# A one-core transformer block with routed experts: its loops written out, its gate turned round in the array

## The chip, the cores and the metric

The kernel runs on one core of a Trainium2 chip. The time is the device time of one execution in microseconds, lower is better. Each engine (TensorE for matmuls, VectorE, ScalarE, GpSimd, and SyncE, which issues transfers) has its own stream of instructions, and semaphores tie the streams together. In the rows PE is TensorE's matmul, PEld its weight load, DVE VectorE, ACT ScalarE, POOL GpSimd and SP SyncE.

## What is computed

Sixteen sequences of 1024 tokens with 256 features pass through an embedding, attention with 16 heads, and a layer of 16 experts of which each token uses two:

```python
h = table[tokens] + bias
h = h + attention(layernorm(h))
h = h + ffn(layernorm(h))

# attention
qkv = x @ w_qkv.T + b_qkv                    # 16 heads of 16 features
attn = softmax(q @ k.T * 16 ** -0.5)         # 1024 x 1024 for each head
out = (attn @ v) @ w_out.T + b_out

# ffn: tokens of all sequences together
logits = xf @ gate_w.T                       # 16 experts: the gate
top_vals, sel = top_k(sigmoid(logits), 2)
weights = top_vals / (top_vals.sum(-1) + 1e-6)
rank = how many earlier choices fell on the same expert
valid = rank < capacity                      # capacity 2560
padded[sel * capacity + rank] = x            # where valid
y = gelu(padded @ w1[e]) @ w2[e]             # for each expert
out = sum over the two choices of weight * y
```

## The kernel before

It has two parts, one after the other, each a block of five engine programs.

**The windows.** `attention_and_routing` works in windows of `WIN` = 128 steps t, windows 0 to 15 for the sixteen sequences and one more at either end: window -1 prepares the first sequence, and window 16 ends the routing of the last sequence. At each step TensorE makes, in row halves of the array, two blocks of scores from which the row maxima are taken (`scores_for_max`, L779, read by VectorE at L618), `LEAD` = 42 steps ahead, and two blocks of transposed scores less the maximum (`scores_less_max`, L785, read by ScalarE's exponential at L470). At each odd step it multiplies four heads of probabilities by the values, four matmuls side by side in the four column quarters (L806, eight records, since an fp32 matmul has two). So the starts of successive L806 groups cut a window into 64 pairs of steps, and I call each the pair of its even step.

**The order of the small work.** A table written by hand (`QK_AT`, `OT_AT`, `V_AT`, `X2_AT`, `GATE_AT`, `RANK_AT`, ...) gives an even step to each small piece: projections of queries and keys ("qk", L711), of values ("v"), transposes ("x2_turn" is that of the second layernorm, L695), the output product, the gate and the ranks. All of them write the one bank `m_ps`, so before each TensorE waits until the piece before it has been read (`taken`). ScalarE or VectorE reads it one step later. The first piece of a window stands at step 0, and the gate at step 96, with qk at 98, 100, 102 and 104.

**The gate.** For sixteen (token tile, feature half) pairs L745 loads a 128x128 piece of `turned` as weights and streams 16 columns of `gw`. ScalarE's exponential (L511) reads the result, VectorE's `choose_experts` follows at steps 98 to 106, the ranks are at step 108 (L754), and at steps 114 and 126 GpSimd sends the rows of the first and then of the second choice to DRAM, eight indirect DMAs each (L442). Between the two VectorE writes the second weight into `xn2`, at step 124, once the first eight have landed (L656).

**The rings.** Each kind of score block goes round three PSUM banks. `RING` is made for the 64 blocks of a group of 32 steps: bank i mod 3, but the last block takes bank 1, so that the next group can begin at bank 0 again. So the last block of each group has to wait for the block two before it and not three, and so has the second block of the next group.

**The loops.** `windows` writes windows -1 and 0 out, runs windows 1 to 14 in a hardware loop (`Fori`) on each engine (SyncE writes one more out), and writes out 15 and 16. That makes 13 jumps back. In the loop the values that semaphores are waited for come from registers, which instructions at L118 work out. The experts' part does the same with pairs of experts: 0 and 7 are written out, 1 to 6 are a loop with five jumps back.

Of the kernel before, what the change touches and what calls it, by code (L numbers as in the profile page):

```python
# [5 lines left out]
P = 128  # L6
# [36 lines left out]
RING = tuple(i % 3 for i in range(SC - 1)) + (1,)  # L43
# [5 lines left out]
QK_AT = (0, 32, 64, 98)  # L49
OT_AT = (8, 40, 72, 106)  # L50
ON_AT = (10, 12, 14, 16)
V_AT = ((18, 22, 42, 44), (78, 80, 82, 110))
# [3 lines left out]
GATE_AT, RANK_AT = 96, 108  # L56
# [8 lines left out]
SEND_AT = (114, 126)  # L65


def table_of_small_work():
# [19 lines left out]
    put(GATE_AT, "gate", -4, 0)  # L88
# [12 lines left out]
def bank_user_before(i):  # L101

    return max(k for k in range(i - SC, i) if RING[k % SC] == RING[i])


def is_int(x):
    return isinstance(x, int)


def wait(eng, sem, value, begun=None):  # L110

    if not is_int(value) or value > 0:
        if begun is not None and not is_int(value):
            value = eng.to_reg(value)
            eng.wait_ge(begun, 1)
        eng.wait_ge(sem, value)  # L118


def attention_and_routing(nc, begun, dram, NB, CAP):
# [5 lines left out]
    with ctx:  # L127
# [17 lines left out]
        gw = sb("gw", [P, CC, E_])  # L145
# [33 lines left out]
        xn2 = sb("xn2", [P, NT, ROW])  # L179
        gate_e = sb("gate_e", [P, NT, E_])  # L180
# [13 lines left out]
        begun_mark = sb("begun_mark", [P, 1])  # L194
# [59 lines left out]
        gate_mm = sem("gate_mm")  # L254
        gate_s = sem("gate_s")
# [15 lines left out]
        def taken(work, w):  # L271
# [5 lines left out]
                "x_turn": (xT_s, b * 4 + part + 1), "x2_turn": (x2T_s, b * 4 + part + 1), "gate": (gate_s, b + 1),  # L277
# [19 lines left out]
        with nc.Block() as block:  # L297

            @block.sync
            def _(sp):  # L300
# [5 lines left out]
                def window(w, flags):  # L306
                    prv, cur, nxt = flags
                    for t in range(WIN):
                        g, o = t // STEPS, t % STEPS
                        if t == 0 and nxt:  # L310

                            wait(sp, emb_in, (w + 1) * 16 * NT, begun)
                            sp.dma_start(tok[:, :], dram["tok"][w + 1]).then_inc(tok_in, 16)
                        if is_int(w) and 0 <= w < 2:
# [8 lines left out]
                        if t == QK_AT[g] + 8 and here(flags, g + 2):  # L323
                            u, gb, b = w * G + g + 2, (g + 2) % G, w + (g + 2) // G
                            if is_int(w) and w < 0:
                                sp.wait_ge(ones_s, PAIR * G)
# [795 lines left out]
```

## Time and profile before

| | |
|---|---|
| median of three runs | 4778.97 us (4776.32 to 4788.12) |
| profiled execution, device time | 4785.39 us |
| its span | 4783.7 us |
| PE busy | 4425.6 us, 93% |
| DVE busy | 3475.9 us, 73% |
| ACT busy | 2976.9 us, 62% |
| POOL busy | 1598.5 us, 33% |
| mean granted TensorE clock | 0.957 |
| window 12, in the loop | 227.52 us |
| window 0, written out, with no routing | 204.90 us |
| one pair of experts | 120.97 us |

The profiled execution took 1.7 us more than its span. The windows fill the first 3695 us and the experts start at about 3785. A stretch of the trace is written A:B in us from the start of the span; a row of stretches gives the length, then the busy time of each engine with the number of its instructions, then the granted TensorE clock (1.00 is 2.4 GHz and 0.50 is 1.2 GHz; between them is a stretch with some of both), the DMA share and GB/s.

### The profile page before, as it was taken

How to read it: one execution, taken by the hardware profiler on the slowest of the kernel's cores; microseconds unless marked ns; L12 is line 12 of the kernel's file. 1: busy time of each engine (PE TensorE's matmuls, PEld its weight loads, DVE VectorE, ACT ScalarE, POOL GpSimd, SP SyncE). 2: the span in 40 equal slices, each digit the busy share in tenths (PEclk: the TensorE clock that was granted, in tenths of full speed). 3: DMA queues.
4: the chain of work that ended last, by engine and by line, in shares of the span. 5: the costliest groups of instructions: out<-in, count | busy, mean ns of one | idle time of the engine just before them, and what ended most of it. 6: DMA issues, size and time to landing. Idle time of an engine off the chain costs nothing. (4 is left out here: it accounts for less than half of the span.)

```text
span 4783.7 us, 92664 instructions
## 1 busy us (share of the span) xinstructions
PE 4425.6 (93%) x26836; PEld 2267.2 (47%) x26836; DVE 3475.9 (73%) x6763; ACT 2976.9 (62%) x5602; POOL 1598.5 (33%) x1209
## 2 busy tenths in 40 slices
PE   5999999999999999999999999999998599999998
PEld 2333333333333333333333333333333499999997
DVE  5888888888888887878887888888882355555553
ACT  0677676777777776767776777777775144444443
POOL 2212323232323223232323231323202255555555
PEclk7999999999999999999999999999996699999999
DMA  2777323222322222233222222322220255555554
GB/s 47 169 159 153 55 37 55 37 46 37 48 40 38 38 37 40 39 49 44 38 37 38 37 38 37 46 41 38 37 28 10 55 104 106 103 106 105 104 106 67
DMA packets 224126, 293.07 MB, mean 61 GB/s; under 512 B 36880, under 2 KB 189200, under 8 KB 223632
## 3 DMA queue, kind: packets, MB, share of 16 engines
q1 hardware_dynamic: 159120, 222.84, 25.6%
q0 software_dynamic: 64512, 64.16, 9.7%
q8 instruction: 247, 4.05, 0.4%
q14 instruction: 247, 2.02, 0.2%
HBM read 77.22 MB, written 135.33 MB: 44 GB/s over the span
## 5 line engine op out<-in xcount | busy, mean ns | idle before, releaser
L618 DVE TENSOR_REDUCE half_max<-s_ps 128x1 f32<-128x512 f32 x4096 | 2611.3, 684 | 634.8 <-PE s_ps L779 621.3
L470 ACT ACTIVATE probs<-s_ps 128x512 f32<-128x512 f32 x4096 | 2217.7, 598 | 997.3 <-PE s_ps L785 971.5
L779 PE MATMUL s_ps<-k_stack,q_stack 48*128 48x512 f32 x4096 | 1569.3, 463 | 76.6 <-DVE half_max L618 63.7
L785 PE MATMUL s_ps<-q_stack,k_stack 50*128 50x512 f32 x4096 | 1571.4, 461 | 40.7 <-issue 36.3
L785 PEld LDWEIGHTS s_ps<-q_stack,k_stack 50*128 50x128 f32 x4096 | 649.2, 189 | 1271.1 <-ACT probs L470 1093.0
L806 PE MATMUL o_ps<-probs,v_sb 128*32 128x512 f32 x8192 | 1125.1, 622 | 0.0
L779 PEld LDWEIGHTS s_ps<-k_stack,q_stack 48*128 48x128 f32 x4096 | 637.4, 190 | 191.0 <-DVE half_max L618 175.7
L904 POOL DMA_INDIRECT out_rows<-y,token_of x320 | 531.8, 1662 | 462.5 <-DVE y L984 238.8
L400 POOL TENSOR_TENSOR qk_part<-qk_full,qk_part 128x512 fp32r<-128x512 f32 x128 | 163.0, 1274 | 1565.3 <-ACT qk_part L487 1565.3
L949 ACT ACTIVATE hid_full<-hid_ps 128x512 f32<-128x512 f32 x320 | 191.6, 599 | 542.8 <-PE hid_ps L1024 542.8
L1036 PE MATMUL y_ps<-w,hid 128*128 128x256 f32 x3840 | 479.5, 285 | 0.0
L1036 PEld LDWEIGHTS y_ps<-w,hid 128*128 128x128 f32 x3840 | 465.3, 192 | 0.1
L1024 PE MATMUL hid_ps<-rowsT,w 128*128 128x512 f32 x1920 | 454.3, 392 | 5.0 <-DVE rowsT L971 5.0
L993 DVE TENSOR_TENSOR hid<-hid_full,hid 128x512 fp32r<-128x512 f32 x320 | 218.8, 691 | 257.3 <-ACT hid L950 257.3
L1024 PEld LDWEIGHTS hid_ps<-rowsT,w 128*128 128x128 f32 x1920 | 357.9, 189 | 77.0 <-issue 2.9
L442 POOL DMA_INDIRECT slot_rows<-xn,slot_at x256 | 251.8, 983 | 405.1 <-DVE xn L599 220.0
L711 PE MATMUL m_ps<-xnT,wqk 128*128 128x512 f32 x512 | 315.2, 701 | 36.1 <-ACT qk_part L487 28.5
L806 PEld LDWEIGHTS o_ps<-probs,v_sb 128*32 128x32 f32 x8192 | 163.1, 109 | 349.4 <-issue 232.4
L984 DVE TENSOR_TENSOR y<-y_ps,weight_of 128x512 f32<-128x512 f32 x160 | 110.7, 692 | 196.9 <-PE y_ps L1036 193.2
L950 ACT ACTIVATE hid<-hid_ps 128x512 fp32r<-128x512 f32 x320 | 189.9, 593 | 0.0
L380 POOL TENSOR_SCALAR var_sb<-mv 128x8 f32<-128x8 f32 x32 | 8.1, 252 | 535.5 <-DVE mv L530 535.5
L719 PE MATMUL m_ps<-wv,xnT 128*128 128x128 f32 x1024 | 149.2, 289 | 24.0 <-DVE o_n L670 16.5
(106 smaller groups left out, 3000.0 us busy)
## 6 DMA issues: line engine op xcount, KB each, us to landing
q_stack<-qk_part SPq DMA_DIRECT2D x384, 128.0 KB, 6.1
k_stack<-qk_part SPq DMA_DIRECT2D x384, 128.0 KB, 6.5
slot_rows<-empty SPq DMA_DIRECT2D x80, 516.0 KB, 8.9
rows<-slot_rows SPq DMA_DIRECT2D x80, 516.0 KB, 4.3
out_rows<-h SPq DMA_DIRECT2D x16, 1024.0 KB, 8.7
w_raw<-in_w SPq DMA_DIRECT2D x32, 512.0 KB, 6.3
out_rows<-y,token_of POOLq DMA_INDIRECT x320, 3.9
slot_rows<-xn,slot_at POOLq DMA_INDIRECT x256
```

What stands on the lines that cost most here:

```text
L442: pool.indirect_dma_start(dram["slots"], bass.IndirectOffsetOnAxis(ap=slot_at[:, n, k:k + 1], axis=0), xn2[:, n, :], None, bounds_check=SL ...
L470: act.activation(probs[(t // 2) % 2][:, 2 * hp + i, :], s2_ps[:, RING[2 * o + i], :], ACT.Exp, scale=HD ** -0.5).then_inc(exp_s, 1)
L618: dve.tensor_reduce(half_max[:, at, step % 2:step % 2 + 1], s1_ps[:, RING[2 * step + i], :], AX.X, ALU.max).then_inc(s1_max, 1)
L711: last = pe.matmul(m_ps[:, :], wqk[:, c, gb, :], xnT[:, c, 512 * half:512 * half + 512], start=(c == 0), stop=(c == CC - 1))
L779: pe.matmul(s1_ps[:, RING[2 * step + i], :], q_stack[gb][at:at + KQ, pair * N + n * P:pair * N + n * P + P], k_stack[gb][at:at + KQ, cols: ...
L785: pe.matmul(s2_ps[:, RING[2 * o + r], :], k_stack[g][at:at + KS, hp * N + mt * P:hp * N + mt * P + P], q_stack[g][at:at + KS, cols:cols + ...
L806: last = pe.matmul(o_ps[32 * hh:32 * hh + 32, :], v_sb[:, g, mt, hh, :], probs[lp % 2][:, hh, :], start=(mt == 0), stop=(mt == NT - 1))
L904: pool.indirect_dma_start(dram["out_rows"], bass.IndirectOffsetOnAxis(ap=token_of[:, k % TE, n:n + 1], axis=0), y[k % 2][:, n, :], None, c ...
L949: act.activation(hid_full[k % 2][:, f, :], hid_ps[:, f, 0:ST], ACT.Gelu).then_inc(gelu_s, 1)
L993: dve.tensor_tensor(hid[k % 2][LO][:, f, :], hid_full[k % 2][:, f, :], hid[k % 2][HI][:, f, :].bitcast(F32), ALU.subtract).then_inc(hid_lo, 1)
L1024: last = pe.matmul(hid_ps[:, f, 0:ST], w1[e_par][a][:, c, f * P:(f + 1) * P], rowsT[par][b][:, c, :], start=((c, a, b) == terms[0]), stop= ...
L1036: last = pe.matmul(y_ps[:, q, (n % 2) * C:(n % 2) * C + C], hid[par][a][:, f, n * P:(n + 1) * P], w2[e_par][b][:, f, :], start=((f, a, b) ...
```

## The change

1. `windows` and `pairs` have no loops: all 18 windows and all 8 pairs of experts are written out on every engine. The registers, the instructions that fill them and the semaphore `begun` go, and every wait is for a constant.
2. `RING` is 3 throughout: block n of the whole kernel takes bank n mod 3 and waits for block n - 3.
3. The gate takes two steps. At step 96 `gw`, padded to 32 columns, is the stationary operand in each of the four column quarters, and 256 rows of tokens stream through each: eight matmuls of 32x256. ScalarE copies the result to `gate_t`, and at step 98 two transposes bring it back to tokens by experts. ScalarE's exponential follows at step 99.
4. What stood at steps 98 to 110 moves back by two, the first sends from 114 to 116. Step 112 was free and now has a "v".
5. The copy of the second weight goes from VectorE at step 124 to GpSimd, right before the second sends.

```diff
-RING = tuple(i % 3 for i in range(SC - 1)) + (1,)
+RING = 3
...
-QK_AT = (0, 32, 64, 98)
-OT_AT = (8, 40, 72, 106)
+QK_AT = (0, 32, 64, 100)
+OT_AT = (8, 40, 72, 108)
...
-GATE_AT, RANK_AT = 96, 108
+GATE_AT, RANK_AT = (96, 98), 110
...
-SEND_AT = (114, 126)
+SEND_AT = (116, 126)
...
-        def windows(eng, window, unrolled=1):
-
-            full = (True, True, True)
-            flags = lambda w: (w >= 1, 0 <= w < NB, w + 1 < NB)
-            window(-1, flags(-1))
-            for w in range(unrolled):
-                window(w, flags(w))
-            with eng.Fori(unrolled, NB - 1) as w:
-                window(w, full)
-            window(NB - 1, flags(NB - 1))
-            window(NB, flags(NB))
+        def windows(window):
+
+            for w in range(-1, NB + 1):
+                window(w, (w >= 1, 0 <= w < NB, w + 1 < NB))
...
                             else:
-                                wait(pool, second_s, w, begun)
+                                wait(pool, sent, (w * 2 - 1) * (16 * NT))
+                                pool.tensor_copy(xn2[:, :, C + 1], weight2[:, :, 1]).then_inc(second_s, 1)
+                                wait(pool, second_s, w)
...
                         elif name == "gate":
-                            act.wait_ge(gate_mm, b + 1)
-                            wait(act, route, b * ROUTE1)
-                            act.activation(gate_e[:, :, :].rearrange("p n e -> p (n e)"), m_ps[:, 0:NT * E_], ACT.Exp,
-                                           scale=-1.0).then_inc(gate_s, 1)
+                            if part == 0:
+                                act.wait_ge(gate_mm, b + 1)
+                                wait(act, gate_turn, b)
+                                act.activation(gate_t[:, :], m_ps[:, 0:2 * P], ACT.Copy).then_inc(gate_t_s, 1)
+                            else:
+                                act.wait_ge(gate_turn, b + 1)
+                                wait(act, route, b * ROUTE1)
+                                act.activation(gate_e[:, :, :].rearrange("p (i n) e -> p i n e", n=2),
+                                               m_ps[:, 0:2 * P].rearrange("p (n i e) -> p i n e", n=2, i=4)[:, :, :, 0:E_], ACT.Exp,
+                                               scale=-1.0).then_inc(gate_s, 1)
...
-                        if t == SEND_AT[1] - 2 and prv:
-                            dve.wait_ge(sent, (w * 2 - 1) * (16 * NT))
-                            dve.tensor_copy(xn2[:, :, C + 1], weight2[:, :, 1]).then_inc(second_s, 1)
...
                     elif name == "gate":
-                        pe.wait_ge(x2T_s, b * 4 + 4)
-                        for n in range(NT):
+                        if part == 0:
+
+                            pe.wait_ge(x2T_s, b * 4 + 4)
                             for c in range(CC):
-                                last = pe.matmul(m_ps[:, E_ * n:E_ * n + E_], turned[:, c, P * n:P * n + P], gw[:, c, :],
-                                                 start=(c == 0), stop=(c == CC - 1))
-                        last.then_inc(gate_mm, 1)
+                                for i in range(4):
+                                    last = pe.matmul(m_ps[32 * i:32 * i + 32, 0:2 * P], gw[:, c, :], turned[:, c, 2 * P * i:2 * P * i + 2 * P],
+                                                     start=(c == 0), stop=(c == CC - 1))
+                            last.then_inc(gate_mm, 1)
+                        else:
+                            pe.wait_ge(gate_t_s, b + 1)
+                            for n in range(2):
+                                last = pe.transpose(m_ps[:, n * P:(n + 1) * P], gate_t[:, n * P:(n + 1) * P], ident[:, :])
+                            last.then_inc(gate_turn, 1)
...
-                            wait(pe, exp_s, (w * G + g) * SC + bank_user_before(2 * o + r) + 1)
-                            pe.matmul(s2_ps[:, RING[2 * o + r], :], k_stack[g][at:at + KS, hp * N + mt * P:hp * N + mt * P + P],
+                            block = (w * WIN + t) * 2 + r
+                            wait(pe, exp_s, block - RING + 1)
+                            pe.matmul(s2_ps[:, block % RING, :], k_stack[g][at:at + KS, hp * N + mt * P:hp * N + mt * P + P],
...
-        def pairs(eng, body):
-
-            body(0, True, False)
-            with eng.Fori(1, PAIRS - 1) as j:
-                body(j, False, False)
-            body(PAIRS - 1, False, True)
+        def pairs(body):
+
+            for j in range(PAIRS):
+                body(j, j == 0, j == PAIRS - 1)
```

TensorE at the end of a window in the loop, before. L118 works out a value to wait for, and L288 is the loop's counter and jump:

```order
L118 REGISTER_ALU
L779 MATMUL s_ps<-k_stack,q_stack 128x512
L118 REGISTER_ALU
L779 MATMUL s_ps<-k_stack,q_stack 128x512
L118 REGISTER_ALU
L785 MATMUL s_ps<-q_stack,k_stack 128x512
L800 ISA
L806 MATMUL o_ps<-probs,v_sb 32x512 x4
L288 REGISTER_ALU
L288 COMPARE_AND_BRANCH
```

The same place in the changed kernel, from the last steps of a window to the first qk of the next:

```order
L780 MATMUL s_ps<-q_stack,k_stack 128x512
L773 MATMUL s_ps<-k_stack,q_stack 128x512 x2
L780 MATMUL s_ps<-q_stack,k_stack 128x512
L801 MATMUL o_ps<-probs,v_sb 32x512 x4
L780 MATMUL s_ps<-q_stack,k_stack 128x512
L773 MATMUL s_ps<-k_stack,q_stack 128x512 x2
L780 MATMUL s_ps<-q_stack,k_stack 128x512
L697 MATMUL m_ps<-xnT,wqk 128x512
```

The counter, the jump and the register instructions are gone, and the next window's scores stand right behind the last L801.

TensorE at steps 96 and 97 of a window in the loop, before:

```order
L779 MATMUL s_ps<-k_stack,q_stack 128x512
L785 MATMUL s_ps<-q_stack,k_stack 128x512
L745 MATMUL m_ps<-gw,turned 128x16 x16
L118 REGISTER_ALU
L785 MATMUL s_ps<-q_stack,k_stack 128x512
```

And steps 96 to 100 in the changed kernel:

```order
L780 MATMUL s_ps<-q_stack,k_stack 128x512
L733 MATMUL m_ps<-turned,gw 32x256 x8
L780 MATMUL s_ps<-q_stack,k_stack 128x512
L773 MATMUL s_ps<-k_stack,q_stack 128x512 x2
L780 MATMUL s_ps<-q_stack,k_stack 128x512
L801 MATMUL o_ps<-probs,v_sb 32x512 x4
L780 MATMUL s_ps<-q_stack,k_stack 128x512
L773 MATMUL s_ps<-k_stack,q_stack 128x512 x2
L780 MATMUL s_ps<-q_stack,k_stack 128x512
L739 MATMUL m_ps<-ident,gate_t 128x128 x2
```

Sixteen narrow matmuls in a row have become eight of 256 columns, and two transposes stand one pair of steps behind them.

GpSimd from the sends of one window to the work of the next, changed kernel (before, both groups of sends stand one behind the other, and the copy is VectorE's):

```order
L425 DMA slot_rows<-xn,slot_at 40960x258 [waits zeroed,slots_s]
L425 DMA slot_rows<-xn,slot_at 40960x258 x7
L422 COPY xn<-weight 128x8 [waits sent]
L425 DMA slot_rows<-xn,slot_at 40960x258 [waits second_s]
L425 DMA slot_rows<-xn,slot_at 40960x258 x7
L387 DMA emb<-in_table,tok 128x256 [waits base_s,tok_in]
L387 DMA emb<-in_table,tok 128x256
L381 TENSOR_TENSOR qk_part<-qk_full,qk_part 128x512 [waits qk_out,qk_fulls]
```

The wait for the first sends now stands in GpSimd's stream, ahead of its gathers and of its half of qk.

## Rows read from the trace of the kernel before

**Rows 1.** The page: the span, and the granted clock in 40 slices.
```profile
span 4783.7 us, 92664 instructions
...
PEclk7999999999999999999999999999996699999999
```

**Rows 2.** Stretches, length, busy PE, PEld, DVE, ACT, POOL: window 12; expert pair 3.
```profile
2807.40:3034.92 227.52, 213.32 (x1279) 84.38 (x1277) 184.73 (x373) 159.66 (x306) 67.82 (x55) 0.96 0.27 39
...
4153.53:4274.50 120.97, 120.97 (x803) 110.91 (x802) 62.38 (x98) 52.68 (x90) 66.24 (x40) 1.00 0.57 104
```

**Rows 3.** Stretches, all engines: step 127 to step 5, at fifteen window borders.
```profile
332.27:342.96 10.69, 10.17 (x56) 3.16 (x55) 7.42 (x13) 7.70 (x16) 3.58 (x4) 1.00 0.87 221
...
3021.97:3038.87 16.90, 13.49 (x56) 4.08 (x55) 7.48 (x13) 7.92 (x16) 9.46 (x11) 0.80 0.09 21
...
3469.15:3479.77 10.62, 10.17 (x56) 3.15 (x55) 7.49 (x13) 7.70 (x16) 7.25 (x8) 1.00 0.02 0
sum 231.78, PE 187.94 PEld 57.29 DVE 112.25 ACT 116.95 POOL 134.69; mean PE 12.53 PEld 3.82 DVE 7.48 ACT 7.80 POOL 8.98
```

**Rows 4.** Timeline of PE at one border: start, length, then idle before.
```profile
3025.95 0.62 PE L785 MATMUL s_ps<-q_stack,k_stack 50*128 50x512 f32 x1 [2.91 <-issue]
```

**Rows 5.** Stretches: step 95 to step 101 of windows 0 to 15.
```profile
282.35:291.86 9.51, 9.17 (x53) 2.93 (x52) 7.33 (x13) 6.66 (x14) 0.00 (x0) 1.00 0.85 212
...
1394.40:1407.21 12.81, 12.81 (x86) 6.66 (x85) 8.80 (x22) 7.49 (x16) 0.00 (x0) 1.00 0.01 3
...
3622.89:3637.90 15.01, 14.37 (x70) 7.17 (x69) 4.74 (x34) 7.59 (x16) 0.00 (x0) 0.63 0.00 0
sum 235.66, PE 234.68 PEld 108.85 DVE 140.12 ACT 120.34 POOL 0.00; mean PE 14.67 PEld 6.80 DVE 8.76 ACT 7.52 POOL 0.00
```

**Rows 6.** Timeline of the gate in window 12: PE.
```profile
2964.51 3.75 PE L745 MATMUL m_ps<-gw,turned 128*128 128x16 f32 x32
```

**Rows 7.** Stretches: step 122 of window 0; steps 122, 126, 92, 94, 34, 36 of window 12.
```profile
323.63:326.37 2.74, 2.38 (x18) 0.85 (x16) 2.48 (x5) 2.20 (x6) 0.00 (x0) 1.00 1.03 270
...
3013.25:3016.07 2.82, 2.48 (x18) 0.92 (x17) 2.48 (x6) 2.20 (x6) 0.00 (x0) 1.00 0.02 6
3018.88:3021.97 3.09, 2.75 (x17) 1.02 (x16) 2.83 (x7) 2.34 (x5) 1.81 (x2) 1.00 0.02 3
...
2956.83:2959.75 2.92, 2.92 (x23) 1.21 (x21) 2.54 (x5) 2.66 (x6) 2.08 (x1) 1.00 0.02 6
2959.75:2962.85 3.10, 3.10 (x23) 1.36 (x21) 2.72 (x5) 2.85 (x6) 0.00 (x0) 1.00 0.00 0
...
2858.52:2861.91 3.39, 3.39 (x21) 1.05 (x19) 2.96 (x7) 2.66 (x6) 1.31 (x2) 1.00 0.02 5
2861.91:2865.79 3.88, 3.46 (x21) 1.05 (x19) 2.57 (x5) 3.21 (x7) 1.27 (x1) 1.00 0.00 0
```

**Rows 8.** Window 15. Stretches: steps 88, 100, 95 to 127; a timeline row of L806.
```profile
3611.74:3614.40 2.66, 2.42 (x16) 0.85 (x14) 0.00 (x0) 2.56 (x6) 2.55 (x3) 1.00 0.00 0
...
3633.77:3637.90 4.13, 3.81 (x14) 0.99 (x13) 2.11 (x15) 2.08 (x5) 0.00 (x0) 0.50 0.00 0
...
3622.89:3692.48 69.59, 65.25 (x242) 21.43 (x241) 8.45 (x52) 35.66 (x69) 15.73 (x16) 0.53 0.01 1
...
3633.77 1.94 PE L806 MATMUL o_ps<-probs,v_sb 128*32 128x512 f32 x8
```

**Rows 9.** Timeline, window 16: gate, exponential, and the copy between the sends.
```profile
3736.70 3.57 PE L745 MATMUL m_ps<-gw,turned 128*128 128x16 f32 x16 [0.78 <-ACT turned L506]
...
3743.72 0.28 ACT L511 ACTIVATE gate_e<-m_ps 128x128 f32<-128x128 f32 x1 [7.16 <-PE m_ps L745]
...
3764.27 0.17 DVE L656 COPY xn<-weight 128x8 f32<-128x8 f32 x1 [11.87 <-DMA slot_rows<-xn,slot_at]
```

**Rows 10.** The page's queues: what the instructions themselves took.
```profile
q8 instruction: 247, 4.05, 0.4%
q14 instruction: 247, 2.02, 0.2%
```

More of the change, by code:

```diff
@@ L87, in table_of_small_work @@
             put(OUT_AT[2 * g + i], "out", -4, 2 * g + i)
-    put(GATE_AT, "gate", -4, 0)
+    for i in range(2):
+        put(GATE_AT[i], "gate", -4, i)
     put(RANK_AT, "rank", -4, 0)
@@ L98, in small_work, with wait, attention_and_routing @@
     return SMALL.get(t)
[L101 to L117, printed above, removed]
+def wait(eng, sem, value):
+    if value > 0:
         eng.wait_ge(sem, value)
-def attention_and_routing(nc, begun, dram, NB, CAP):
+def attention_and_routing(nc, dram, NB, CAP):
     SLOTS = E_ * CAP
@@ L341, in window @@
                         if t == OUT_AT[-1] + 2 and prv:
-                            wait(sp, h2_s, w * NT, begun)
+                            wait(sp, h2_s, w * NT)
                             sp.dma_start(dram["out"][w - 1], h2[:, :, :]).then_inc(h2_st, 16)
-                windows(sp, window, 2)
-                wait(sp, h2_st, 16 * NB, begun)
+                windows(window)
+                wait(sp, h2_st, 16 * NB)
             @block.gpsimd
             def _(pool):
-                pool.memset(begun_mark[:, :], 0.0).then_inc(begun, 1)
                 pool.memset(ident[:, :], 0.0).then_inc(consts, 1)
@@ L384, in layer_norm @@
                         return
-                    wait(pool, rstd_done, b + 1, begun)
+                    wait(pool, rstd_done, b + 1)
                     for n in range(NT):
@@ L445, in _ @@
                 pool.wait_ge(consts, CONSTS)
-                windows(pool, window)
+                windows(window)
                 pool.wait_ge(zeroed, 16 * (BLOCKS + 1))
-                wait(pool, sent, NB * 16 * 2 * NT, begun)
+                wait(pool, sent, NB * 16 * 2 * NT)
             @block.scalar
@@ L686, in _ @@
                 dve.tensor_tensor(b_o[:, :], m_ps[:, 0:C], b_o[:, :], ALU.add).then_inc(b_o_s, 1)
-                windows(dve, window)
+                windows(window)
             @block.tensor
@@ L777, in scores_for_max @@
                             cols = pair * N + step % 2 * 512
-                            wait(pe, s1_max, (w + 3) * (G * SC) + ((lu - 3 * G) * SC + bank_user_before(2 * step + i) + 1))
-                            pe.matmul(s1_ps[:, RING[2 * step + i], :], q_stack[gb][at:at + KQ, pair * N + n * P:pair * N + n * P + P],
+                            block = u * SC + 2 * step + i
+                            wait(pe, s1_max, block - RING + 1)
+                            pe.matmul(s1_ps[:, block % RING, :], q_stack[gb][at:at + KQ, pair * N + n * P:pair * N + n * P + P],
                                       k_stack[gb][at:at + KQ, cols:cols + 512], start=True, stop=True).then_inc(s1_s, 1)
@@ L824, in _, with experts @@
                 pe.wait_ge(b_o_s, 1)
-                windows(pe, window)
-def experts(nc, begun, dram, CAP):
+                windows(window)
+def experts(nc, dram, CAP):
     ST = CAP // TE
@@ L954, in _ @@
                 turned_high(0, 0)
-                pairs(act, body)
+                pairs(body)
             @block.vector
@@ L1004, in _ @@
                 split_weights(0, 0, (1,))
-                pairs(dve, body)
+                pairs(body)
                 copy_out(NI - 1, 1, TE - 1)
@@ L1053, in _ @@
                 turn(0, 0, 1)
-                pairs(pe, body)
+                pairs(body)
                 second_product(NI - 1, 1, 1, 2 * E_)
```

99 lines of the change are left out of this document (50 added, 49 removed).

## Prediction, made before the changed kernel ran

> **What bounds the kernel now.** I read the page first. TensorE's clock stands at nine tenths in most slices of the first 30, and at ten in nearly all of the experts' [rows 1]. Next I read the two stages by stretches. In an expert pair TensorE is busy for the whole 120.97 us at full clock [rows 2], so nothing but TensorE's own work counts there. A window in the loop takes 227.52 us, and all its engines have gaps [rows 2]. So I cut it at the starts of the L806 groups and laid the same piece of many windows side by side. Almost all pairs repeat to 0.02 us from window to window, and two places don't. One is the window's border: where TensorE jumps back, steps 127 to 5 take 15 to 17 us; where one window follows another in written-out code (0 to 1, and 14 to 15) they take 10.69 and 10.62 [rows 3]. The other is the gate: steps 95 to 101 take 9.51 us in window 0, which has no gate, and between 12.81 and 17.39 where there is one, by whether the clock falls; in window 5 it stayed at 1.00 and the stretch took 12.81 [rows 5]. The change goes at both places.
>
> **The borders.** After the last L806 TensorE starts nothing until 3025.95, with 2.91 us idle that no other engine ended [rows 4], and the stretch has a mean clock of 0.80 [rows 3]: the pause is paid once, and then once more because the work behind it runs at half clock. All fifteen stretches sum to 231.78; less the two written-out ones that leaves 210.47 for thirteen jumps. Written out, they would be 13 x 10.65 = 138.5. **Gain 72.0 us.** What could fill the place? VectorE has 7.48 us of work in those stretches and ScalarE 7.8, both with room in 10.65. GpSimd (9.46 us there) now waits for its first sends itself and begins them two steps later, but nothing holds its second group until VectorE has reached step 124 any more. Behind that wait stand its gathers and its half of qk at steps 4 and 8, which feeds transfers that TensorE needs at step 22: seven pairs of steps, some 20 us of cover. Without it, TensorE would wait for a transfer there.
>
> The Trainium skill (Runtime: NRT & Kernel Launch, section Instruction fetch mechanics) says that a taken branch to code outside the fetched window costs a fetch. By that the experts' five jumps should pay as well, and at 5.5 us each the total would be 28 us lower than mine. The trace says otherwise: pair 3, which begins and ends at a jump, takes 120.97 us with TensorE busy for 120.97 [rows 2]. I take **nothing for the experts**.
>
> **The instructions.** Two queues brought 6.07 MB [rows 10] for 92664 executed instructions [rows 1], 65 bytes each. So the loop's rounds were fetched each time they ran; the longer program fetches no more than now. Nothing.
>
> **The gate in windows 1 to 14.** The sixteen stretches sum to 235.66; less window 0 and window 15 that is 211.14, 15.08 each [rows 5]. What replaces it: L745 alone was 3.75 us [rows 6]. Eight matmuls of 256 columns in four column quarters are as many columns as one L806 group, whose four have 512. The trace has no such step beside scores; the nearest below is a pair with four transposes, 2.92 us, and above a pair with a qk that waits for its reader, 3.88, while a qk that doesn't is 3.39 [rows 7]. I take 3.6 for the pair of step 96, since it has qk's amount of array time and waits a little for the last x2_turn. The pair of step 98 has two transposes, which wait for ScalarE's copy: that is the pattern of x2_turn, 2.92, and no more than 3.39 [rows 7]. Then two qk pairs, 3.40 and 3.43, the latter a little dearer for VectorE's reciprocal. Step 112 was a free pair of 2.82 [rows 7] and is filled, which pays for the extra slot. In all 3.6 + 2.92 + 3.40 + 3.43 - 2.82 = 10.53. Saved 4.55 a window, **gain 64 us**; by the bounds 53 to 74. VectorE's expert choice now runs beside scores at full speed, but in window 5 it did so already.
>
> **The rings.** At step 126 of a loop window the pair takes 3.09 us against 2.82 two pairs earlier, and at 94 it takes 3.10 against 2.92 at 92 [rows 7]. Steps 30, 62, 94 and 126 hold the last block of a group, which waits for the exponential of the block two before. With three banks throughout I expect the plain value. Over the four places that is 0.2 to 0.35 each, 1.06 a window for fourteen windows, and some 3 us for windows 0 and 15: **gain 18 us**, between 0 (if the pairs are longer for another reason) and 27 (if windows 0's 0.41 at each place is the measure). For VectorE's own ring I take nothing: where its group ends it is busy without a gap.
>
> **The registers.** The same free pair is 2.74 us in written-out window 0 and 2.82 in the loop [rows 7]. I find this difference at eleven pairs of 64 and at none with more TensorE work: 0.08 x 11 x 14 = **12 us**. Nearer 0 if DMA or neighbours cause it.
>
> **The tail of window 15.** From step 86 there are no more scores for maxima, and TensorE's load is lighter. Before the gate such a pair takes 2.66 us at clock 1.00. The gate drops the clock, it never comes back, and pairs take 4.13; steps 95 to 127 take 69.59 us [rows 8]. Without the drop: 3.6 + 2.9 + 14 x 2.70 + 0.6 for two pieces of small work = 44.9. **Gain 25 us** if the clock holds through 45 us of light load, of which the trace shows only the 10 before the gate; otherwise about 4.
>
> The Trainium skill (TensorE: Matmul & The Clock Gate, section Part 1) lets the clock fall after idleness and rise with activity. By that the tail is safe. But in this trace TensorE is busy 65.25 of 69.59 us at a mean clock of 0.53 [rows 8] and does not rise, so "busy" isn't all that counts, and I leave a quarter for the other outcome.
>
> **Window 16.** Here every engine waits for the one before. From the gate's start at 3736.70 to the exponential at 3743.72 are 7.0 us at half clock [rows 9]. The new way: 1.9 for the matmuls (an L806 group at half clock [rows 8]), 0.4 copy, 0.6 transposes, 0.1 between: 3.0. **Gain 4 us.** The copy between the sends, 0.17 us on VectorE [rows 9], becomes GpSimd's; the hand-over goes and a slower copy comes, nil.
>
> **The sum.** 72 + 64 + 18 + 12 + 25 + 4 = 195, hence 4785.4 - 195 = 4590 us. That the profiled execution lies 6.4 above the median of 4779 I leave alone: what varies between runs is most likely how often the gate drops the clock (12.81 or 17.39), and that goes.
>
> **The rivals.**
> 1. *The tail falls back.* All as above, but in window 15 the light load loses the clock soon after the gate. 21 us less: 4611. For it: the 0.53. Chance 0.25.
> 2. *The gate still drops the clock.* Window 5 against the mean is 15.08 - 12.81 = 2.27, times 14 is 32: 4622, and with the tail 4643. The skill's TensorE page (Part 4) says transposes don't count as busy; that speaks for it. Against it: pairs with four transposes at clock 1.00 just before the gate [rows 7]. Chance 0.08.
> 3. *The jump is not the cause of the pause*, but something else at the window's border, instruction blocks or the semaphores. 72 stay: 4662. Against it: the two written-out borders without a pause [rows 3]. Chance 0.04.
> 4. *Slower.* Written-out code stalls for its instructions within the windows. One pause as at a border costs 5.5 us with its half-clock work, so it needs 38 of them, more than two in each of 18 windows, to use up the 195 and 14 more: 4800. Window 0, written out and with the heaviest DMA traffic, has none. Chance 0.02.
>
> **How the numbers follow.** The forecast has 0.58, and 0.03 is left for what I haven't thought of. The bounds of gate, rings and registers are about 15 us either way, so 4575 to 4607 for the forecast alone; the range goes on to rivals 1 and 2, to 4630. Below, 4570. A measurement of this kernel can tell 0.3%, 14 us, from no change. Faster by more: 0.97; within: 0.01; slower: 0.02.
>
> **What would show it.** Borders of 10.6 us with no idle "issue" and clock 1.00; steps 95 to 103 in 13.0 to 14.1 us at clock 1.00; free pairs of 2.74 and the four ring pairs no longer than their neighbours; light pairs of 2.7 at the end of window 15; experts at 120.97. I am wrong if steps 96 and 98 wait for ScalarE's copy for longer than an x2_turn does, or if a clock of 0.50 shows in the middle of the windows.

## The result, and the profile after

The changed kernel takes 4654.18 us (median of four, 4649.45 to 4662.28), against 4777.65 of the kernel before beside it. The ratio is 0.9739, 95% interval 0.9717 to 0.9761. It is faster by 2.6% and was forecast faster by 4%. The time lies 24 us above the top of my range and 64 above the forecast. The profiled execution took 4649.5 us, so 135.9 less than that of before, where I had summed 195.

The page of the changed kernel, its span and its granted clock:

```profile
span 4647.8 us, 72339 instructions
...
PEclk7899999999999999999999999999998799999999
```

The nines of [rows 1] are still there: something still drops the clock in most windows. It is not the borders. Here are the stretches from step 127 to step 5 that answer to [rows 3]: those at the ends of windows 12 and 14, and the sum of all fifteen (columns as there):

```profile
2928.28:2938.95 10.67, 10.25 (x57) 3.17 (x55) 7.85 (x14) 8.00 (x16) 2.44 (x3) 1.00 0.10 26
...
3362.02:3372.67 10.65, 10.23 (x56) 3.16 (x54) 7.84 (x14) 8.00 (x16) 1.27 (x1) 1.00 0.00 0
sum 159.83, PE 153.51 PEld 47.44 DVE 117.50 ACT 120.25 POOL 78.32; mean PE 10.23 PEld 3.16 DVE 7.83 ACT 8.02 POOL 5.22
```

Every border takes 10.61 to 10.67 us at clock 1.00, and the sum went from 231.78 to 159.83. It is not the gate either. Steps 95 to 101, as in [rows 5], windows 5 and 12, and the sum of all sixteen:

```profile
1361.60:1371.03 9.43, 9.43 (x70) 3.25 (x69) 8.03 (x14) 7.73 (x17) 0.00 (x0) 1.00 0.01 3
...
2870.09:2879.52 9.43, 9.43 (x70) 3.26 (x69) 8.03 (x14) 7.74 (x17) 0.00 (x0) 1.00 0.00 0
...
sum 150.29, PE 148.73 PEld 51.29 DVE 121.58 ACT 123.07 POOL 0.00; mean PE 9.30 PEld 3.21 DVE 7.60 ACT 7.69 POOL 0.00
```

235.66 became 150.29, and no window loses the clock here. Part of the difference is work that has moved on to later steps; over steps 95 to 117, windows 1 to 14 went from 589.2 to 503.8 us. The clock falls somewhere else, where I had not looked. I compared each pair of steps of windows 1 to 14 in both kernels. One stretch got much longer, steps 117 to 125. In the kernel before, window 12 and the sum of sixteen:

```profile
3007.22:3018.88 11.66, 10.25 (x67) 3.77 (x66) 10.52 (x22) 8.32 (x17) 3.89 (x4) 1.00 0.03 5
...
sum 191.10, PE 168.48 PEld 60.20 DVE 157.96 ACT 133.45 POOL 62.32; mean PE 10.53 PEld 3.76 DVE 9.87 ACT 8.34 POOL 3.89
```

And in the changed kernel, windows 7, 8 and 12 and the sum:

```profile
1833.36:1846.29 12.93, 9.98 (x68) 3.50 (x66) 11.42 (x22) 8.34 (x18) 7.80 (x9) 1.00 0.13 15
2046.20:2060.46 14.26, 11.40 (x67) 3.80 (x65) 11.40 (x22) 8.46 (x18) 9.74 (x11) 0.88 0.12 12
...
2906.03:2924.37 18.34, 15.72 (x67) 4.95 (x65) 11.50 (x23) 8.94 (x18) 12.85 (x14) 0.63 0.11 12
...
sum 241.41, PE 196.70 PEld 64.34 DVE 171.38 ACT 136.38 POOL 151.10; mean PE 12.29 PEld 4.02 DVE 10.71 ACT 8.52 POOL 9.44
```

Three grades of the same thing: 1.3 us more than before where the clock holds (two windows of these fourteen), 2.5 to 4.1 where it falls for a moment, and 6.5 to 6.7 where it falls again and again. Window 15, which has no such work to wait for, gets shorter there, with a clock of 1.00 where it was 0.50. Over windows 1 to 14 the stretch went from 163.16 to 214.98 us. The waits of the changed kernel name the cause (engine, tile and line, releaser: total us, times, longest us):

```profile
PEld s_ps L780 <- DMA k_stack<-qk_part: 42.9, 15, 3.2
...
PE s_ps L780 <- DMA k_stack<-qk_part: 29.3, 15, 2.3
```

Fifteen times, once in each window from 0 to 14, TensorE waits for the transfers that bring queries and keys to the next group. The waits of before have one such at this line, a single one on the weight load:

```profile
PEld s_ps L785 <- DMA k_stack<-qk_part: 0.8, 1, 0.8
```

The timeline of the changed kernel shows the chain in window 8. GpSimd splits its half of qk, SyncE issues twelve transfers one after the other (first and last shown), TensorE gets to step 118 and stops, and the L801 group behind it already runs at half clock (1.93 us for what took 1.06):

```profile
2032.59 1.28 POOL L381 TENSOR_TENSOR qk_part<-qk_full,qk_part 128x512 fp32r<-128x512 f32 x1 [6.01 <-ACT qk_part L470]
...
2033.90 0.59 SPq L314 DMA_DIRECT2D q_stack<-qk_part  x1
...
2040.92 0.59 SPq L316 DMA_DIRECT2D k_stack<-qk_part  x1
...
2046.20 1.06 PE L801 MATMUL o_ps<-probs,v_sb 128*32 128x512 f32 x8
...
2049.01 0.50 PE L780 MATMUL s_ps<-q_stack,k_stack 50*128 50x512 f32 x1 [1.75 <-DMA k_stack<-qk_part]
...
2051.07 1.93 PE L801 MATMUL o_ps<-probs,v_sb 128*32 128x512 f32 x8
```

The last transfer lands 8.1 us after its issue (2049.01 less 2040.92). In the kernel before, the twelfth was issued at 2998.24 and TensorE needed it at 3008.22, 10.0 us later:

```profile
2998.24 0.59 SPq L334 DMA_DIRECT2D k_stack<-qk_part  x1
...
3008.22 0.50 PE L785 MATMUL s_ps<-q_stack,k_stack 50*128 50x512 f32 x1
```

With 8.1 us to land that leaves a slack of 1.9 us. In the trace of before the last of the twelve in fact landed 8.5 to 8.7 us after its issue in windows 1 to 14, so the slack there was 1.3 to 1.5. SyncE issues these transfers eight steps after the first qk of group 3, at step 106 before and at 108 now, because qk itself moved from 98 to 100. The reader stands at step 118 in both (`LEAD` of 42 steps before the next group). Two steps are some 3.6 us here; the slack is used up, and what is left is the wait, 1.95 us on average (29.3 over 15). The first sends of GpSimd also stand two steps later, at 116, but the transfers take no longer to land for it: 6.8 to 8.5 us for the last one.

### The profile page after: what moved, and what is told of

Its sections match the earlier page's. It is cut to its first block and busy times, and to the rows that moved or that the text cites. A ratio compares the mean times of both kernels' runs of the same rounds, so it can differ in the third digit from the quotient of the medians.

```text
span 4647.8 us, 72339 instructions
## 1 busy us (share of the span) xinstructions
PE 4304.0 (93%) x26612; PEld 2178.6 (47%) x26612; DVE 3472.2 (75%) x6747; ACT 2965.3 (64%) x5618; POOL 1588.9 (34%) x1224
## 5 line engine op out<-in xcount | busy, mean ns | idle before, releaser
L773 PE MATMUL s_ps<-k_stack,q_stack 48*128 48x512 f32 x4096 | 1551.7, 462 | 55.8 <-DVE half_max L607 39.7
L780 PE MATMUL s_ps<-q_stack,k_stack 50*128 50x512 f32 x4096 | 1537.7, 456 | 35.0 <-DMA k_stack<-qk_part 29.3
L801 PE MATMUL o_ps<-probs,v_sb 128*32 128x512 f32 x8192 | 1118.2, 618 | 0.0
L897 POOL DMA_INDIRECT out_rows<-y,token_of x320 | 519.7, 1624 | 474.0 <-DVE y L977 186.8
L801 PEld LDWEIGHTS o_ps<-probs,v_sb 128*32 128x32 f32 x8192 | 162.9, 109 | 355.4 <-issue 220.8
L697 PE MATMUL m_ps<-xnT,wqk 128*128 128x512 f32 x512 | 296.1, 662 | 34.6 <-ACT qk_part L470 27.1
```

Source lines behind the costliest of these rows:

```text
L697: last = pe.matmul(m_ps[:, :], wqk[:, c, gb, :], xnT[:, c, 512 * half:512 * half + 512], start=(c == 0), stop=(c == CC - 1))
L773: pe.matmul(s1_ps[:, block % RING, :], q_stack[gb][at:at + KQ, pair * N + n * P:pair * N + n * P + P], k_stack[gb][at:at + KQ, cols:cols + ...
L780: pe.matmul(s2_ps[:, block % RING, :], k_stack[g][at:at + KS, hp * N + mt * P:hp * N + mt * P + P], q_stack[g][at:at + KS, cols:cols + 512 ...
L801: last = pe.matmul(o_ps[32 * hh:32 * hh + 32, :], v_sb[:, g, mt, hh, :], probs[lp % 2][:, hh, :], start=(mt == 0), stop=(mt == NT - 1))
L897: pool.indirect_dma_start(dram["out_rows"], bass.IndirectOffsetOnAxis(ap=token_of[:, k % TE, n:n + 1], axis=0), y[k % 2][:, n, :], None, c ...
```

## The experiments

Four questions: is it the move by two steps that costs, and how much; what is the new gate worth by itself; where did the rings' 18 us go; and can the move be kept without its price. The kernel before was timed beside them: its median was 4780.27 us beside `gate_no_turn`, `old_gate`, `old_gate_shift` and `halves`, and 4774.47 beside `unroll_only`, `ot_later` and `halves_ot_later`.

### The new gate without its second half, on the old steps

The changed kernel, but without the two transposes and ScalarE's copy, and so with nothing to shift the later work. The exponential reads untransposed sums, so this kernel sends its tokens to the wrong experts; it is there for its times alone.

```diff
-QK_AT = (0, 32, 64, 100)
-OT_AT = (8, 40, 72, 108)
+QK_AT = (0, 32, 64, 98)
+OT_AT = (8, 40, 72, 106)
...
-GATE_AT, RANK_AT = (96, 98), 110
+GATE_AT, RANK_AT = (96, 96), 108
...
-SEND_AT = (116, 126)
+SEND_AT = (114, 126)
...
-    for i in range(2):
-        put(GATE_AT[i], "gate", -4, i)
+    put(GATE_AT[0], "gate", -4, 0)
```

> Changed kernel with the two transposes and ScalarE's copy left out (the exponential reads the untransposed sums, so the routing is another) and with all later work back on its old steps: qk at 98, ranks at 108, first sends at 114. Theory (the transfers of q and k for the group that begins at step 118 land too late because qk stands two steps later): the stretch from step 117 to 125 falls from about 15.4 us to about 11.5, no wait of TensorE for a transfer is left at step 118, and the total is 4595 us. Rival 1 (the three banks throughout or GpSimd's copy make the stall): the stretch stays at 15 us or so and the total at 4645 to 4650. Rival 2 (the clock falls through the light load of the transposes): no clock below 1.00 in the windows, but the wait for the transfer stays, 4620.

Measured: 4604.07 us (4594.16 to 4615.19), ratio 0.9625 (0.9597 to 0.9652). It came within 9 us of the expectation. The sum of steps 117 to 125 over sixteen windows:

```profile
sum 194.58, PE 164.37 PEld 56.47 DVE 164.40 ACT 136.77 POOL 110.37; mean PE 10.27 PEld 3.53 DVE 10.27 ACT 8.55 POOL 6.90
```

The stretch is back at 194.58 against 191.10 before, and the clock is 1.00 in every window but the last. With its transfers on the old steps TensorE doesn't wait for them. What is left at step 118 is a wait for VectorE, of 1.19 to 1.37 us in windows 0 to 14, and behind it the clock holds in all fifteen. In window 12:

```profile
2880.48 0.50 PE L763 MATMUL s_ps<-k_stack,q_stack 48*128 48x512 f32 x1 [1.19 <-DVE half_max L602]
```

### The old gate, on the old steps and on the new

Both have the loops written out, the rings and GpSimd's copy, but the old gate at step 96. The second keeps all later work two steps later, as if the second half of a gate stood at 98. So the shift is tried without the new gate.

```diff
+                        for n in range(NT):
                             for c in range(CC):
...
+                                last = pe.matmul(m_ps[:, E_ * n:E_ * n + E_], turned[:, c, P * n:P * n + P], gw[:, c, 0:E_],
+                                                 start=(c == 0), stop=(c == CC - 1))
...
+GATE_AT, RANK_AT = (96, 96), 108
```

In the second kernel the last line reads `(96, 96), 110`, and `QK_AT`, `OT_AT`, `V_AT` and `SEND_AT` stay as changed.

> Changed kernel with the old gate (sixteen narrow matmuls, no transposes) at step 96 and all later work on its old steps; written-out loops, three banks throughout and GpSimd's copy stay. Theory: no stall at step 118; against a changed kernel without the stall (4595) it pays the gate again, 14 x 5.1 = 71 us, and the tail of window 15 and window 16, 30 us: 4696 us. So written-out loops with rings and copy are worth about 84 us of the 4779. Rival 1 (banks or copy make the stall): stall at 117 to 125 stays, 4745 us.

> As old_gate, but the work behind the gate stands two steps later, as in the changed kernel, and step 98 is empty. Theory: the wait for the transfers at step 118 comes back although the gate is the old one, steps 117 to 125 grow by 3.5 us a window, 15 windows: 45 to 60 us more than old_gate, 4745 us. Rival (the stall belongs to the new gate or its transposes): the same time as old_gate within 5 us.

Measured: 4695.11 us (4683.79 to 4703.61), ratio 0.9825 (0.9795 to 0.9855), and 4753.23 us (4740.26 to 4770.56, ten runs), ratio 0.9949 (0.9933 to 0.9965). With the old gate the shift alone costs 58 us. With the new one the changed kernel stands 50 us above `gate_no_turn`, which also lacks the transposes and the copy. Waits and the sum of steps 117 to 125 in the shifted kernel:

```profile
PEld s_ps L766 <- DMA k_stack<-qk_part: 46.9, 15, 3.3
...
PE s_ps L766 <- DMA k_stack<-qk_part: 33.2, 15, 2.4
```

```profile
sum 262.35, PE 219.18 PEld 72.41 DVE 171.13 ACT 136.38 POOL 166.82; mean PE 13.70 PEld 4.53 DVE 10.70 ACT 8.52 POOL 10.43
```

It has the same fifteen waits. In `old_gate` this stretch makes 181.1 us over windows 0 to 14, here 251.7, and the stretch is 178.1 in `gate_no_turn`. The medians of `old_gate` and `gate_no_turn` differ by 91 us; that is what the new gate's matmuls are worth where nothing else moves. The two profiled executions differ by 72.7, of which 68.4 are steps 95 to 103 of windows 1 to 14, so some 18 of the 91 are spread between runs.

### The loops alone

The kernel before, with windows and expert pairs written out and nothing else changed.

```diff
-            with eng.Fori(unrolled, NB - 1) as w:
-                window(w, full)
...
+            for w in range(-1, NB + 1):
+                window(w, (w >= 1, 0 <= w < NB, w + 1 < NB))
```

> The kernel before with windows and expert pairs written out and nothing else changed: old gate, old rings, VectorE's copy, old steps. Theory: the thirteen borders lose 72 us and free pairs go from 2.82 to 2.74, some 6 us: 4700 us, 4 to 10 above old_gate (4695), since the rings alone give less than the 18 us that I forecast; pairs at steps 94 and 126 keep 3.10 and 3.15 here. If the rings gave 18 it would be 4713. If the pause at the border had another cause than the jump (rival 3 of the prediction) the borders would keep 16 us and the total 4770.

Measured: 4686.82 us (4676.07 to 4687.66), ratio 0.9806 (0.9788 to 0.9824). It is 13 us better than expected. About that much came from the tail of window 15, for which I had counted nothing: it went from 69.6 to 54.7 us in the profiled execution. It is not slower than `old_gate`, which has the rings and GpSimd's copy besides. So these two bring nothing together that can be measured. Pairs 118, 120 and 126 of window 12 in this kernel:

```profile
2938.53:2941.75 3.22, 2.40 (x19) 0.83 (x17) 3.08 (x9) 2.22 (x5) 2.31 (x3) 1.00 0.03 3
2941.75:2944.49 2.74, 2.74 (x20) 0.97 (x18) 2.48 (x5) 1.75 (x4) 1.58 (x2) 1.00 0.03 1
2950.16:2953.31 3.15, 2.81 (x17) 1.01 (x17) 2.78 (x5) 2.56 (x6) 1.95 (x2) 1.00 0.01 0
```

Pair 120 has gone from 2.82 to 2.74, as I had charged to the registers. In `gate_no_turn`, where the rings go through, pair 118 of window 12 is

```profile
2877.32:2880.91 3.59, 2.40 (x18) 0.83 (x17) 3.45 (x9) 2.52 (x5) 2.67 (x4) 1.00 0.17 51
```

3.59 where `unroll_only` has 3.22. By the means of windows 1 to 14, between this kernel and `old_gate`, the rings (with GpSimd's copy) shorten pair 94 by 0.25 us and 126 by 0.41. They also shorten the pairs of steps 20, 52, 84 and 116 by 0.4 to 0.6, and each time the next pair or two get longer by about as much (by 1.4 behind step 20). VectorE is busy through those pairs with row maxima and attention output. My reading, which no run isolates, is that TensorE writes its scores earlier but VectorE reads them no earlier, so that the wait comes one pair later.

### The transfers in two halves

The changed kernel, but SyncE moves each q and k block in two column halves of 64 KB, the first half four steps after the first qk and the second after eight: 24 transfers instead of 12, twelve of them four steps sooner.

```diff
-                        if t == QK_AT[g] + 8 and here(flags, g + 2):
+                        if t - QK_AT[g] in (4, 8) and here(flags, g + 2):
...
+                            half = (t - QK_AT[g]) // 4 - 1
+                            cols = slice(512 * half, 512 * half + 512)
...
-                            wait(sp, split_s, u * 2 + 2)
+                            wait(sp, split_s, u * 2 + half + 1)
```

> Changed kernel in which SyncE moves q and k in two halves of 512 columns, the first as soon as GpSimd has made its half (four steps earlier), 24 transfers of 64 KB for a group in place of 12 of 128 KB. Theory: half of the bytes are gone before the last half starts, the last lands 2 to 4 us sooner, and TensorE's wait of about 2 us at step 118 shrinks to less than 0.5: 4595 to 4610 us. If the time from issue to landing were fixed whatever is in the queue, the last issue would be as late as now and the time stays at 4650. Rival 1 (banks or copy): 4650.

Measured: 4618.95 us (4604.52 to 4643.03), ratio 0.9653 (0.9625 to 0.968). That is 35 us less than the changed kernel, and 9 above the top of what was expected. The execution with the trace was the slowest of the four, 4643.03. All computation is that of the changed kernel. The page gives the transfers' size and median time to landing, in the changed kernel and then here:

```profile
k_stack<-qk_part SPq DMA_DIRECT2D x384, 128.0 KB, 6.6
```

```profile
k_stack<-qk_part SPq DMA_DIRECT2D x768, 64.0 KB, 2.2
```

The waits for them at step 118 are gone but for one of 0.6 us:

```profile
PE s_ps L782 <- DMA k_stack<-qk_part: 0.6, 1, 0.6
```

And yet the clock still falls in eleven of the windows 0 to 14. Steps 117 to 125, window 2 and the sum:

```profile
740.02:754.35 14.33, 12.69 (x67) 4.25 (x66) 11.11 (x22) 8.56 (x18) 9.42 (x11) 0.76 0.28 96
...
sum 230.79, PE 201.12 PEld 66.48 DVE 169.03 ACT 137.11 POOL 143.32; mean PE 12.57 PEld 4.15 DVE 10.56 ACT 8.57 POOL 8.96
```

The timeline of window 2 shows what TensorE waits for now. VectorE does the end of one group's maxima (L614 to L618), then an attention output (L654, L658) and only then reads scores again:

```profile
741.94 0.25 DVE L654 RECIPROCAL rsum<-m_ps 128x16 f32<-128x16 f32 x1
742.22 0.42 DVE L658 TENSOR_TENSOR o_n<-m_ps,rsum 128x256 f32<-128x256 f32 x1
742.56 2.47 DVE L609 TENSOR_REDUCE half_max<-s_ps 128x1 f32<-128x512 f32 x4
...
743.30 0.50 PE L775 MATMUL s_ps<-k_stack,q_stack 48*128 48x512 f32 x1 [1.31 <-DVE half_max L609]
...
745.00 1.22 PE L775 MATMUL s_ps<-k_stack,q_stack 48*128 48x512 f32 x2
```

1.31 us idle, and from 745.00 on the same two L775 matmuls take 1.22 us instead of 0.73. So a second wait had stood behind the first: the reads of `o_turn` at step 117, in the middle of VectorE's busiest piece. It is not new, since `gate_no_turn` and `old_gate` have it too. But there it was 1.2 to 1.4 us, and the clock fell behind it in one window of thirty. Here it was 1.52 to 1.61 in ten windows, which all lost the clock, and 1.31 or 1.32 in four, of which one did. No run shows why it is longer in the ten.

### The output product two steps later, without and with the halves

The changed kernel with the first `o_turn` of groups 0, 1 and 3 moved from local step 20 to 22, away from the end of a group's maxima. Two neighbours take the freed places.

```diff
-V_AT = ((18, 22, 42, 44), (78, 80, 82, 112))
-X_AT = (46, 48, 50, 54)
+V_AT = ((18, 20, 42, 44), (78, 80, 82, 112))
+X_AT = (46, 48, 50, 52)
...
-OT0_AT, MAX_AT = 20, 24
+OT0_AT, MAX_AT = (22, 22, 20, 22), 24
```

> Changed kernel in which the transpose of the heads' results stands two steps later in groups 0, 1 and 3 (22, 54, 118 in place of 20, 52, 116, in exchange with a v and an x_turn), so that VectorE's two instructions on it no longer fall behind its chain of row maxima at the group's end. Theory: TensorE's idle time behind VectorE's chain at steps 22, 54, 118 shrinks from 1.3 us, but the wait for the transfers at 118 stays: 4635 to 4650 us, near the changed kernel. Rival (VectorE's chain, not the transfer, is what makes the stretch 117 to 125 long): 4600.

> halves and ot_later together. Theory: in halves TensorE no longer waits for a transfer at 118 but still for 1.3 us for VectorE's chain, and most windows lose the clock there for 3 to 10 us. With the chain shorter the clock holds: steps 117 to 125 in 14.3 us, a clock of 1.00 through the windows, 4580 to 4595 us and less spread between runs than halves (4605 to 4643). Rival (the clock's fall has nothing to do with that idle time): 4619 with the same spread.

Measured: 4635.94 us (4629.91 to 4643.15), ratio 0.9702 (0.9686 to 0.9718), and with both 4585.73 us (4580.47 to 4594.14), ratio 0.9598 (0.9581 to 0.9614). Both within what was expected. Alone, the later output leaves the transfers late: TensorE waits for them 15 times, 29.5 us in all. With both, steps 117 to 125 hold full clock in windows 0 to 14 (window 12 and the sum):

```profile
2849.68:2861.26 11.58, 10.63 (x71) 3.91 (x69) 10.93 (x22) 8.43 (x18) 7.25 (x9) 1.00 0.04 4
...
sum 194.11, PE 176.26 PEld 63.04 DVE 167.66 ACT 136.45 POOL 114.25; mean PE 11.02 PEld 3.94 DVE 10.48 ACT 8.53 POOL 7.14
```

This version beats both kernels: 4.0% under the one before, 68 us under the changed one. It computes all that they do. Removing the wait alone gave 35 us and moving the output alone 18. Together they gave 68, more than the 53 of their sum. The profiled executions show it more clearly. Steps 117 to 125 of windows 0 to 14 sum to 230.8 us in the changed kernel, 214.3 with the halves, 237.7 with the later output, and 177.4 with both. So either wait is enough to lose the clock, and what the later output gained alone came from elsewhere: steps 5 to 95 of windows 1 to 14, 2112.5 us before it and 2102.2 after.

## Why the prediction was wrong, point by point

The differences of the two profiled executions, put in the forecast's own terms (us):

| term | forecast | measured |
|---|---|---|
| thirteen borders | 72.0 | 71.9 |
| gate, pairs 96 to 102, windows 1 to 14 | 64 | 70.6 |
| tail of window 15 | 25 | 26.2 |
| window 16, gate to exponential | 4 | 3.8 |
| rings, registers and all that remains | 30 | 19.6 |
| late transfers, steps 117 to 125, windows 0 to 14 | not seen | -56.2 |
| sum | 195 | 135.9 |

**The step that failed** is the cost of the move. I wrote what stands behind GpSimd's wait, found "its half of qk at steps 4 and 8, which feeds transfers that TensorE needs at step 22", with seven pairs of cover, and stopped there. The qk of group 3 is the same chain of work, and the change moves it: from 98 to 104 to 100 to 106. I counted its matmuls on TensorE ("two qk pairs, 3.40 and 3.43") and charged for the extra slot with the free pair at 112. I didn't follow its product through ScalarE, GpSimd and SyncE's twelve transfers to the reader at step 118, which doesn't move. None of my four rivals was this wait. The rows for it were in the trace of before, 10.0 us from the last issue to the reader against 8.5 to 8.7 to land. The page's median for such a transfer, 6.5 us, wouldn't have been enough: it is the last of twelve that counts. The ledger prices the step at 56.2 us: 51.8 in windows 1 to 14 (214.98 less 163.16) and 4.3 in window 0 (15.77 less 11.43). Against `gate_no_turn`, which has the same rings, it is 52.7. By the medians of `old_gate_shift` and `old_gate` it is 58. That this is so near is partly chance: in their profiled executions the stretch itself grew by 70.6 us, and other stretches gave 9 back. Of the 56.2 us, 21.3 are idle time of TensorE, and 34.8 are busy time, mostly the same matmuls at half clock. Pair 118 is 1.72 us longer on average, pairs 120 to 124 together 1.98. In windows 6, 12 and 14 the half clock reaches pair 126 too, some 4 us that the table has under all that remains.

**The borders** were right to 0.1 us, in mechanism and size. With no jump left the 2.91 us of idle "issue" are gone, and so is the half clock behind them; the same 71.9 to 72.2 appear in every kernel with its loops written out, `unroll_only` among them. Rival 3 is excluded by that.

**The experts** were right too. Pair 3 with its jumps gone:

```profile
4017.64:4138.61 120.97, 120.97 (x803) 110.94 (x801) 62.40 (x98) 52.64 (x90) 65.68 (x40) 1.00 0.58 106
```

120.97 us, as in [rows 2]. The Trainium skill (Runtime: NRT & Kernel Launch, Instruction fetch mechanics) has a taken branch out of the fetched window pay for a fetch. At the borders of windows the trace agrees, with 2.8 us idle on average (36.3 over thirteen) and 5.5 us in all at each, and here it shows nothing.

**The gate** was undersized. The pairs of steps 96, 98, 100 and 102, window 12:

```profile
2870.09:2873.42 3.33, 3.33 (x35) 1.18 (x33) 2.59 (x5) 2.68 (x6) 0.00 (x0) 1.00 0.00 0
2873.42:2876.15 2.73, 2.73 (x20) 1.03 (x18) 2.35 (x4) 2.73 (x7) 0.00 (x0) 1.00 0.00 0
2876.15:2879.52 3.37, 3.37 (x20) 1.06 (x19) 3.09 (x7) 2.33 (x6) 0.00 (x0) 1.00 0.00 0
2879.52:2882.91 3.39, 3.39 (x21) 1.13 (x19) 3.39 (x12) 2.18 (x5) 0.00 (x0) 1.00 0.02 5
```

I took 3.6 + 2.92 + 3.40 + 3.43 and got 3.33 + 2.73 + 3.37 + 3.39. Eight matmuls of 256 columns cost 0.6 us over a free pair of 2.74, and two transposes nothing that can be seen. The means over fourteen windows (3.33, 2.76, 3.38, 3.39) make 0.49 a window, 6.9 in all. Rival 2, the clock falling at the gate, didn't occur in windows 1 to 14 of any of the five kernels that have the new gate. In window 15 of three of them it fell in pair 102, already in the light load of the tail. Why the new gate holds the clock isn't proved. In both gates TensorE is busy throughout, and only the one that streams 16 columns at a time drops the clock.

**Rings and registers** made up the term that fell short. In `unroll_only` fourteen pairs are shorter by 0.06 to 0.08 us than before, where I had counted eleven, some 15 us in all, and pairs 108 and 114 gave 0.20 and 0.19 more. But pairs 20, 22, 94 and 126 got longer there, by 6 us in all. The rings' 18 are not to be had. At 94 and 126 the pairs are shorter with the new rings (`old_gate`), as forecast; at 30 and 62 they were never longer for that reason in the loop (3.63 and 3.70 in both kernels). What is gained at steps 20, 52, 84 and 116 is lost in the pairs behind. `old_gate` at 4695 and `unroll_only` at 4687 overlap, so the net is nil.

**The tail** kept the clock in the profiled execution, but barely. Window 15, steps 95 to 127, in the changed kernel and then in `halves`:

```profile
3519.18:3562.54 43.36, 37.32 (x228) 12.27 (x227) 8.38 (x51) 35.03 (x71) 13.36 (x15) 1.00 0.01 1
```

```profile
3491.26:3553.03 61.77, 57.38 (x229) 16.61 (x227) 8.37 (x51) 35.78 (x70) 15.93 (x17) 0.59 0.01 1
```

Of the five profiled kernels with the new gate only this one held it (the others: 48.0, 58.0, 61.7 and 61.8 us), and before its gate it too ran three pairs at about 0.5. Rival 1 with its 0.25 was the likelier case for this light load, at 5 to 18 us of the 21 that I had priced. Nor does a shorter tail need the new gate. With the old one and the loops written out it took 53.2, 56.2 and 54.7 us (`old_gate`, `old_gate_shift`, `unroll_only`), against 69.6 with the loops, and there the clock came back after 20 to 27 us. So 13 to 16 us came without the new gate, and why the clock goes one way or the other there isn't shown.

**Window 16** has the gate's new chain in full. Its start, the copy, the transposes and the exponential:

```profile
3605.17 1.94 PE L733 MATMUL m_ps<-turned,gw 128*32 128x256 f32 x16 [0.78 <-ACT turned L489]
...
3607.16 0.38 ACT L495 ACTIVATE gate_t<-m_ps 128x256 f32<-128x256 f32 x1 [2.14 <-PE m_ps L733]
...
3607.69 0.66 PE L739 MATMUL m_ps<-ident,gate_t 128*128 128x128 f32 x2 [0.59 <-ACT gate_t L495]
3608.39 0.28 ACT L499 ACTIVATE gate_e<-m_ps 128x128 f32<-128x128 f32 x1 [0.84 <-PE m_ps L739]
```

3.22 us from 3605.17 to 3608.39 against 7.0 before [rows 9]; I had put 3.0 together from 1.9, 0.4, 0.6 and 0.1.

Without the late transfers the other terms give 4785.4 - 192.1 = 4593 us, 3 from the forecast. That is partly luck: the gate was 7 too low and the rings too high. It also says where the forecast would have ended had the move been followed through. With the 1.9 us of slack the wait would have been about 3.6 - 1.9 = 1.7 us in each of fifteen windows, which gives 4616, and with the clock falling at each as at a border, where 2.9 us of idle cost 5.5 in all, some 4639. With the slack of 1.4 that the trace of before had, the same two sums give 4623 and 4653.

## What to carry to other kernels

When a piece of work is moved, follow what it produces through every engine and queue to the first reader that does not move, and subtract: the time from the last issue to that reader, less the time that the last transfer of the batch takes to land. If the slack is smaller than the move, the change brings a new wait; here at most 1.9 us against 3.6. And on a TensorE that is nearly full, price a wait that loses the clock at about twice its length (5.5 us for 2.9 at the borders, 4.7 for 2.2 in `old_gate_shift`), and look for a second one close behind it.

## What the runs showed of the hardware

**A short wait is enough to lose TensorE's clock, though not always.** The Trainium skill (TensorE: Matmul & The Clock Gate, Part 1) has the clock fall after idleness. Here it fell from 2.4 to 1.2 GHz after a wait of 1.75 us (window 8 of the changed kernel) and after one of 1.31 us in `halves`, while in window 7 of the changed kernel a wait of 1.82 left it at 1.00. Longer waits lost it more often. Over windows 0 to 14 of the kernels here, the waits at step 118 and what came with them were:

| wait | kernels | windows | clock fell |
|---|---|---|---|
| 0.7 to 1.0 us, for VectorE | before, `unroll_only` | 30 | 0 |
| 1.2 to 1.4 us, for VectorE | `gate_no_turn`, `old_gate`, `halves` | 34 | 2 |
| 1.5 to 1.6 us, for VectorE | `halves` | 10 | 10 |
| 1.6 to 2.5 us, for the transfers | changed, `old_gate_shift`, `ot_later` | 45 | 42 |

So whether it falls differs between windows with the same instructions. That may also be the spread between runs: `halves` ranged over 39 us and the changed kernel over 13, but only one execution of each has a trace.

**Smaller transfers landed much sooner.** Twelve of 128 KB, issued 0.63 us apart, had a median of 6.0 to 6.6 us to landing and the last one up to 8.5; of 64 KB, 2.2 us. SyncE's issue took 0.59 us for each. Halving the size, with half of them issued earlier, took two thirds of the time away, so it can't be mostly a fixed cost. Twelve transfers of 128 KB at 0.63 us each ask for 208 GB/s, those of 64 KB for half; that the first stand in line for the DMA engines is my estimate from these rows, and no run separates it from the earlier start of half of them.

**Instructions were fetched as they ran.** The changed kernel executes 72339 instead of 92664 instructions, and the two instruction queues brought 4.62 MB instead of the 6.07 of [rows 10]:

```profile
q8 instruction: 212, 3.47, 0.3%
...
q14 instruction: 140, 1.15, 0.1%
```

That is 64 and 65.5 bytes for each executed instruction. The longer program fetched less than the loop, since the loop's register instructions and jumps fell away.
